# Bouncing six of eight attention chunks through DRAM, and moving small work between engines

### What does this kernel compute?

```python
def _L1_gnn_ref(x, S, W, U):          # x (4096, 256), S = adj (4096, 4096)
    S = S + jnp.eye(n, dtype=S.dtype)
    h = x @ W
    scores = h @ U @ h.T
    mask = S > 0
    scores = jnp.where(mask, scores, -jnp.inf)
    att = jax.nn.softmax(scores, axis=-1)
    att = att * mask.astype(att.dtype)
    S_tilde = S * att
    return S_tilde @ h
...
    x = _layernorm(x + _L1_gnn_ref(x, adj, L1_gnn_W, L1_gnn_U), axis=-1)
```

### What was edited?

In every four chunks, one (0 and 4 of a tile) is transposed by TensorE and three take the way through DRAM, instead of two and two. The ring in DRAM has six slots instead of four, the returned parts have two buffers instead of one, the steps of the TensorE transposes and the value products move by one (`PE_AV` 10 to 11, `DMA_PARTS` 13 to 14, `DMA_AV` 14 to 15), and the order of issue on SyncE is rewritten. GpSimd adds the identity only to the chunk that holds the tile's diagonal and otherwise only increments a semaphore, for which its loop is unrolled into bodies with fixed columns. The last step of the layer norm, subtract and scale, goes from one VectorE instruction to two on ScalarE, with a new small VectorE instruction for the negated mean. Core of the diff:

```diff
     PPB = BODY // 2
     Q = 4
     B = P // Q
-    Z = 4
-    BY_PE, BY_DMA = 0, 1
-    PE_AV, DMA_FLIP, DMA_PARTS, DMA_AV = 10, 8, 13, 14
+    BOUNCED = 3
+    Z = 6
+    DPB = BODY // 4 * BOUNCED
+    TURN_LAGS = {2: 10, 5: 9}
+    PE_AV, DMA_FLIP, DMA_PARTS, DMA_AV = 11, 8, 14, 15
...
-        flip = sb("flip_parts", [P, 2, CH], F32R)
+        flip = sb("flip_parts", [P, 2, 2, CH], F32R)
         flip_raw = sb("flip_raw", [P, 2, CH], F32)
         q = sb("q", [P, FT, 2, 2 * P], F32R)
-        strip = sb("strip", [P, (2 * NC - 1) * P], BF16)
...
         def slot(a):

-            return NC if a == 2 * NC - 1 else a % NC
+            return NC if a == NC else a % NC
...
         def of_pe(s, back):

-            return (s - back) % 2 == BY_PE
-
-        def nth(k, s, back):
-
-            return PPB * k + (s - back) // 2
+            return (s - back) % 4 == 0
+
+        def nth_pe(k, s, back):
+
+            return BODY // 4 * k + (s - back) // 4
+
+        def nth_dma(k, s, back):
+
+            return DPB * k + BOUNCED * ((s - back) // 4) + (s - back) % 4 - 1

...
+            def bounce_out(k, a):
+
+                m = nth_dma(0, a, 0)
+                sp.wait_ge(flipped, DPB * k + m + 1)
+                sp.dma_start(z_dram[m % Z, :, :], adj[:, a, :]).then_inc(z_out[m % Z], 16)
+
+            def bounced(k, m):
+
+                sp.wait_ge(z_out[m % Z], 16 * (DPB // Z * k + m // Z + 1))
+
+            def bounce_in(k, m, row_sent=None):
+
+                if not is_static(k) or DPB * k + m >= 2:
+                    sp.wait_ge(flipped_lo, DPB * k + m - 1)
+                bounced(k, m)
                 for b in range(Q):
-                    if turnover and b == Q - 1:
-                        sp.wait_ge(out_sent[j // 4], 16 * k)
-                    sp.dma_start(flip_raw[b * B:(b + 1) * B, j % 2, :].rearrange("k (a e) -> k a e", a=Q),
-                                 z_dram[j % Z, :, :].rearrange("(a k) (b e) -> b k a e", a=Q, b=Q)[b])\
-                        .then_inc(z_back[j % 2], 16)
-
-            def eight(k):
-                for j in range(PPB):
-                    i = PPB * k + j
-                    turnover = j in (2, 6) and (not is_static(k) or k >= 1)
-                    bounce_out(k, j)
-                    if not is_static(k) or 1 <= i < PAIRS - PPB + 1:
-                        sp.wait_ge(weighted, 2 * i)
-                        adj_load(i + PPB - 1, (j - 1) % PPB)
-                    bounce_in(k, j, turnover)
+                    if row_sent is not None and b == Q - 1:
+                        sp.wait_ge(out_sent[row_sent], 16 * k)
+                    sp.dma_start(flip_raw[b * B:(b + 1) * B, m % 2, :].rearrange("k (a e) -> k a e", a=Q),
+                                 z_dram[m % Z, :, :].rearrange("(a k) (b e) -> b k a e", a=Q, b=Q)[b])\
+                        .then_inc(z_back[m % 2], 16)
+
+            def next_pair(k, j, m):
+
+                if not is_static(k) or k + 1 < NT // 2:
+                    bounced(k, m)
+                    adj_load(PPB * k + PPB + j, j)
+
+            def body(k):
+                later = not is_static(k) or k >= 1
+                for g in range(BODY // 4):
+                    m, turnover = BOUNCED * g, later and g % 2 == 0
+                    bounce_out(k, 4 * g + 1)
+                    if later or g >= 1:
+                        bounce_in(k, m - 1)
+                    bounce_out(k, 4 * g + 2)
+                    next_pair(k, 2 * g, m)
                     if turnover:
-                        x1_load(2 * k + j // 4, j // 4)
-                    if j in (1, 5) and (not is_static(k) or k >= 1):
-                        store(2 * k - 2 + j // 4, j // 4)
-
-            eight(0)
+                        store(2 * k - 2 + g // 2, g // 2)
+                    bounce_out(k, 4 * g + 3)
+                    bounce_in(k, m)
+                    next_pair(k, 2 * g + 1, m + 2)
+                    bounce_in(k, m + 1, g // 2 if turnover else None)
+                    if turnover:
+                        x1_load(2 * k + g // 2, g // 2)
+
+            body(0)
             with sp.Fori(1, NT // 2 - 1) as k:
-                eight(k)
-            eight(NT // 2 - 1)
+                body(k)
+            body(NT // 2 - 1)
+            bounce_in(NT // 2 - 1, DPB - 1)
...
+            def ready(k, s, ahead, lowest):
+
+                p, lowest, s = k + (s + ahead) // BODY, lowest + (s + ahead) // BODY, (s + ahead) % BODY
                 u, c = s // NC, s % NC
+                first = TPB // 2 * c
                 pool.wait_ge(adj_in[s // 2], 16 * (p + 1))
-                col = s * CH + (p % 2) * (2 * P) + u * P
-                off = (NC - 1 - c) * P + (p // 2) * P
-                at = adj[:, :, :].rearrange("p c n -> p (c n)")[:, ds(col, P)]
-                nc.gpsimd.tensor_tensor(at, at, strip[:, ds(off, P)], ALU.add).then_inc(diag_added, 1)
-
-            def step(k, s):
+                if first <= lowest < first + TPB // 2:
+                    at = adj[:, :, :].rearrange("p c n -> p (c n)")[:, ds(s * CH + (2 * (p - first) + u) * P, P)]
+                    nc.gpsimd.tensor_tensor(at, at, ident[:, :], ALU.add).then_inc(adj_ready, 1)
+                else:
+                    if first <= lowest + TPB // 2 < first + TPB // 2 or (c == 0 and lowest >= 4):
+                        pool.wait_ge(adj_ready, BODY * p + s)
+                    pool.sem_inc(adj_ready, 1)
+
+            def step(k, s, lowest):
                 if live(k, s, 8):
                     t = BODY * k + s - 8
                     a = (s - 8) % BODY
                     pool.wait_ge(exp_done, t + 1)
                     nc.gpsimd.tensor_tensor(pm[:, slot(a), :], pm[:, slot(a), :], adj[:, a, :], ALU.mult)\
                         .then_inc(weighted, 1)
+                if not of_pe(s, DMA_PARTS) and live(k, s, DMA_PARTS):
+                    b = nth_dma(0, s, DMA_PARTS) % 2
+                    pool.wait_ge(flipped_hi, nth_dma(k, s, DMA_PARTS) + 1)
+                    nc.gpsimd.tensor_tensor(by_run(flip[:, b, LO, :]), raw_runs(b),
+                                            by_run(flip[:, b, HI, :]).bitcast(F32),
+                                            ALU.subtract).then_inc(flipped_lo, 1)
                 if live(k, s, -AHEAD):
-                    diag(k, s, AHEAD)
-                if not of_pe(s, DMA_PARTS) and live(k, s, DMA_PARTS):
-                    i = nth(k, s, DMA_PARTS)
-                    b = (s - DMA_PARTS) // 2 % 2
-                    pool.wait_ge(flipped_hi, i + 1)
-                    nc.gpsimd.tensor_tensor(by_run(flip[:, LO, :]), raw_runs(b), by_run(flip[:, HI, :]).bitcast(F32),
-                                            ALU.subtract).then_inc(flipped_lo, 1)
+                    ready(k, s, AHEAD, lowest)
...
             for s in range(AHEAD):
-                diag(0, s, 0)
-            walk(pool, step)
+                ready(0, s, 0, 0)
+            for k in range(4):
+                for s in range(BODY):
+                    step(k, s, k)
+            for first in range(4, NT // 2 - 2, 2):
+                with pool.Fori(first, first + 2) as k:
+                    for s in range(BODY):
+                        step(k, s, first)
+            for k in range(NT // 2 - 2, NT // 2 + 2):
+                for s in range(BODY):
+                    step(k, s, k)

...
+                lag = TURN_LAGS.get(s % NC)
+                if lag and live(k, s, lag):
+                    e = nth_pe(k, s, lag)
                     act.wait_ge(turn_done, e + 1)
                     if not is_static(k) or e >= 1:
                         act.wait_ge(pe_av_done, e)
                     nc.scalar.activation(turned[:, HI, :], turnP[:, :], ACT.Copy).then_inc(turned_hi, 1)
                 if not of_pe(s, DMA_PARTS) and live(k, s, DMA_PARTS):
-                    i = nth(k, s, DMA_PARTS)
-                    j = (s - DMA_PARTS) // 2 % PPB
-                    uses = (PPB // 2) * k + ((s - DMA_PARTS) // 2) // 2
-                    act.wait_ge(z_back[j % 2], 16 * Q * (uses + 1))
-                    if not is_static(k) or i >= 1:
-                        act.wait_ge(dma_av_done, i)
-                    nc.scalar.activation(by_run(flip[:, HI, :]), raw_runs(j % 2), ACT.Copy).then_inc(flipped_hi, 1)
+                    i, m = nth_dma(k, s, DMA_PARTS), nth_dma(0, s, DMA_PARTS)
+                    act.wait_ge(z_back[m % 2], 16 * Q * (DPB // 2 * k + m // 2 + 1))
+                    if not is_static(k) or i >= 2:
+                        act.wait_ge(dma_av_done, i - 1)
+                    nc.scalar.activation(by_run(flip[:, m % 2, HI, :]), raw_runs(m % 2), ACT.Copy)\
+                        .then_inc(flipped_hi, 1)
+                if s % NC == 2 and of_tile(k, s, 3):
+                    n, r = 2 * k + s // NC - 3, 1 - s // NC
+                    act.wait_ge(nmean_ready, n + 1)
+                    act.wait_ge(rstd_ready, n + 1)
```

(105 more changed lines are left out.)

### What did one profiled run look like?

The page is one execution under the profiler, slowest core; times in us unless marked ns, Lnnn a source line. Parts: engine busy times, 40 slices in busy tenths (PEclk is TensorE's granted clock), DMA queues, the critical chain, the costliest instruction groups (busy, mean ns, idle before and its releaser), DMA issues. The chain is left out here.

```text
span 1699.5 us, 28711 instructions
## 1 busy us (share of the span) xinstructions
PE 1647.4 (97%) x8272; PEld 1375.7 (81%) x8272; DVE 1091.8 (64%) x2484; ACT 755.1 (44%) x1462; POOL 654.2 (38%) x715
## 2 busy tenths in 40 slices
PE   8999999999999999999889999999999999999996
PEld 6888888888888888888768888888888888888875
DVE  5555445555565666656666777777776777776774
ACT  5555444445543444434424434434444444444443
POOL 0000000000000000000257777777787787787785
PEclk9999999999999999999999999999999999999998
DMA  7655555556555555556555555555555555555542
GB/s 285 216 201 193 185 189 187 178 194 217 192 191 188 203 204 200 188 192 204 179 182 167 166 186 169 170 179 168 174 181 163 179 172 171 181 170 172 180 154 91
DMA packets 173561, 312.80 MB, mean 184 GB/s; under 512 B 19280, under 2 KB 101200, under 8 KB 173520
## 3 DMA queue, kind: packets, MB, share of 16 engines
q1 hardware_dynamic: 166608, 299.70, 53.8%
q10 hardware_dynamic: 6912, 12.59, 2.0%
HBM read 261.88 MB, written 50.33 MB: 184 GB/s over the span
## 5 line engine op out<-in xcount | busy, mean ns | idle before, releaser
L423 DVE TENSOR_TENSOR adj_parts<-adj_raw,adj_parts 128x512 fp32r<-128x512 f32 x512 | 349.9, 691 | 305.1 <-ACT adj_parts L275 304.5
L275 ACT ACTIVATE adj_parts<-adj_raw 128x512 fp32r<-128x512 f32 x512 | 320.9, 631 | 390.0 <-PE aggP L561 380.5
L914 POOL TENSOR_TENSOR pm<-pm,adj 128x512 f32<-128x512 f32 x256 | 343.4, 1342 | 187.3 <-ACT pm L969 187.2
L252 POOL TENSOR_TENSOR rstd<-veps,neg_half 128x1 f32<-128x1 f32 x32 | 18.0, 563 | 803.1 <-DVE veps L506 803.1
L1059 DVE CUSTOM_DVE_ANT_0 pm<-scoreP,bias 128x512 f32<-128x512 f32 x256 | 176.2, 688 | 143.9 <-PE scoreP L1101 142.4
L976 ACT ACTIVATE turned<-turn_att 128x512 fp32r<-128x512 f32 x128 | 76.8, 600 | 344.4 <-PE turn_att L1143 344.4
L969 ACT ACTIVATE pm<-pm,nmax 128x512 f32<-128x512 f32 x256 | 182.6, 714 | 99.4 <-DVE nmax L1068 99.4
L1116 PE MATMUL accP<-node_x,flip_parts 128*128 128x512 f32 x512 | 198.5, 421 | 22.3 <-POOL flip_parts L922 22.2
L559 PE MATMUL aggP<-adj_parts,node_x 128*128 128x512 f32 x512 | 201.6, 394 | 7.8 <-DVE adj_parts L423 7.8
L1099 PE MATMUL scoreP<-node_h,q 128*128 128x512 f32 x512 | 202.6, 396 | 1.2 <-DVE q L994 1.2
L559 PE MATMUL aggP<-adj_parts,node_h 128*128 128x512 f32 x512 | 202.3, 395 | 0.0
(11 more groups left out here) (140 smaller groups left out, 2803.3 us busy)
## 6 DMA issues: line engine op xcount, KB each, us to landing
adj_raw<-adjT SPq DMA_DIRECT2D x256, 512.0 KB, 3.4
adj<-adjN SPq DMA_DIRECT2D x128, 512.0 KB, 3.5
zd<-adj SPq DMA_DIRECT2D x128, 256.0 KB, 2.1
flip_raw<-zd SPq DMA_DIRECT2D x512, 64.0 KB, 2.1
src_raw<-xT SPq DMA_DIRECT2D x8, 512.0 KB, 4.1
h1T<-outT ACTq DMA_DIRECT2D x8, 512.0 KB, 3.6
src_raw<-h1T SPq DMA_DIRECT2D x8, 512.0 KB, 5.2
rows<-x_rows SPq DMA_DIRECT2D x32, 128.0 KB, 3.9
```

The costliest lines, as they stand in the source:

```text
L275: return nc.scalar.activation(out, value, ACT.Copy)
L423: return nc.vector.tensor_tensor(out, value, high.bitcast(F32), ALU.subtract)
L914: nc.gpsimd.tensor_tensor(pm[:, slot(a), :], pm[:, slot(a), :], adj[:, a, :], ALU.mult)\
```

### What were the times without the change?

| | |
|---|---|
| time, median of 3 runs | 1701.12 us (1699.87 to 1702.44) |
| the profiled execution | 1701.33 us, its span in the profile 1699.5 us |
| PE busy | 1647.4 us, 97% of the span |
| PEld busy | 1375.7 us, 81% |
| DVE busy | 1091.8 us, 64% |
| ACT busy | 755.1 us, 44% |
| POOL busy | 654.2 us, 38% |
| 1200 to 1300 us (attention): PE, DVE, ACT, POOL busy | 98.09, 73.03, 42.50, 78.02 us; DMA share 0.54 |
| TensorE's granted clock from 1200 to 1300 us | 1.00 of full speed |

### Did it help?

Run time went up by 3.1%.

The changed kernel takes 1754.38 us (median of 4 runs, 1750.13 to 1757.23) against 1701.28 us: a ratio of 1.031, 95% interval 1.0285 to 1.0336. It is 53 us slower, outside the predicted range and on the other side.

A forecast was written before the change was run, and what follows sets the result against it. The prediction took TensorE to bound the attention stage, busy 98.09 of 100 us. From 1701 us, minus 36 for removed transposes, plus 4 at the kernel's end, it made 1669 us, range 1645 to 1700 us (8 times in 10).

The forecast's parts named there:

- TensorE's saved transposes: Attention stage, TensorE: transposes of 64 of 256 chunks removed, about 4 x 0.14 = 0.56 us each, 36 us saved.
- a longer end: End of the kernel: one more DRAM trip in line, read 2.1, copy about 0.6, GpSimd 1.34 us; estimated 4 us added.
- TensorE's own idle time is small; I let it neither shrink nor grow: Attention stage: TensorE idles 5.7 us in 300 us, all behind GpSimd's low part of a returned chunk; taken as unchanged.
- the mask lies off the path: Attention stage: row scaling and mask were taken to lie off the path; no time was given for them.
- for GpSimd I had 19.2 us a tile: GpSimd per tile of 8 chunks: 19.9 us before, 19.2 after, in a tile shortening from 25.5 to about 24.4 us.
- The danger I named: DRAM trips fall behind, SyncE issuing in order; TensorE waits 1 us more per four chunks: +64 us, about 1733; slower 0.13.

### Why was the prediction wrong?

The forecast was 1669 us: TensorE's saved transposes take 36 us off, a longer end adds 4 us. Measured were 1754 us.

**Main cause.** The change made TensorE wait, by the order in which the other engines do their work after a tile's last mask. Two moves in the diff do it together: VectorE's low part of a TensorE-transposed chunk was moved from the front of its step to behind a 32x32 transpose, a mask and a mask bias, and TensorE's transpose of chunk 0 was moved one step later. With only the first put back the kernel took 1688.7 us, 66 us less; with only the second put back 1694.6 us, 60 us less. With either one alone in it the changed kernel is faster than the one before (ratios 0.9944 and 0.9916), and only with both is it slower; a kernel with neither was not run, so what each costs by itself is open. With both, chunk 0's low part ended 11.2 us after the tile's last mask (6.5 us before the change, 9.0 us with the low part in front, 7.8 us with the transpose put back). TensorE waited 0.97 us a tile for it, and 1.49 us before chunk 2 against 0.68 us at the like place before the change. The two waits feed each other: the first alone, 0.97 us in 32 tiles, is 31 us, but with the low part in front the second fell too, to 0.64 us a tile. By which links it fell was not measured one by one. One more order belongs to it: with ScalarE's copy and GpSimd's low part of the returned chunk 2 put ahead of a new tile's first exponential and product, the wait before chunk 2 fell to 0.12 us and the kernel took 1720.2 us, 34 us less.

**The step that failed** is "TensorE's own idle time is small; I let it neither shrink nor grow", with its companion that the mask lies off the path. That idle time grew from 0.68 to 2.46 us a tile. I compared busy sums per engine, and they were near enough: for GpSimd I had 19.2 us a tile, and 220.1 us in the 11.1 tiles of a 300 us stretch make 19.8 us, of a tile of 27 us, so GpSimd was not the limit. But the kernel before already left TensorE idle for 0.68 us a tile at the end of a chain: last mask, maximum, exponential, product, low part. What is put into such a chain can come out as a wait of TensorE. The change puts two low parts of 1.35 us ahead of GpSimd's third product of a tile where there was one, and VectorE's 32x32 transpose, which waits for that product, ahead of the low part that TensorE needs. This order had to be priced, not only the sums.

**The danger I named was the wrong one.** I feared the trips through DRAM: too few landing buffers and SyncE's stores held up behind reads. The waits were there in the trace (SyncE waited for GpSimd 174 us of 700, though 122 us before the change as well), as were slower reads (2.7 us to land, not 2.1, and 4 x 0.45 us to issue, which I had left out). But with a third landing buffer, for which one of the two mask buffers was given up, SyncE's wait before a read fell from 136 to 55 us and the kernel took 1770.7 us. With one more step for the trip it took 1737.6 us, with both 1728.8 us. So more room for the trip gained 17 and 26 us in that order of work, and neither run came back to the 1701 us of the kernel before; with the low part in front, the same two buffers and the same lag ran at 1688.7 us. Where the trips did hold TensorE up it was through the order: with the returned chunk ahead of exponential and product and the transpose of chunk 0 put back, each copy of chunk 2 began 0.1 us after its read had landed, the product behind it came late, and the kernel took 1700.3 us where 1670 to 1690 us were expected. The longest wait of an off-path queue does not tell what it costs: TensorE's wait for VectorE was only 21 us of 700 in the same list, and moving back the four lines behind it gave 66 us.

**The transposes' price was too high.** I took a chunk's four weight loads of 0.14 us each as its cost. Where nothing waits, the next instruction starts 0.35 us after the first of the four (1317.82 to 1318.17 us), so 64 chunks are worth about 22 us, not 36. With the low part in front, the time from the first mask to the last was 781.1 us instead of 804.2 us, 23 us less for 256 chunks.

**The end of the kernel** costs 8.2 us more, not 4: from the last mask to the end 36.7 us before, 44.9 us after and 45.0 us with the low part in front. It explains most of why the fastest variant gains 14 us and not 23.

**The clock.** From 900 to 1500 us TensorE's granted clock was 0.97 to 0.98 after and 1.00 before; it is a mean of stretches at full speed (2.4 GHz) and at half (1.2 GHz), in which a 512-column matmul took up to 632 ns instead of 395. The matmuls cost an estimated 0.46 us a tile by it, about 15 us in all. With the low part in front, and TensorE waiting 0.64 us a tile, it was back at 1.00 from 1000 to 1500 us. That fits a consequence of the waits, but it is not shown: with one more step for the trip TensorE still waited 2.06 us a tile, and the clock was 1.00 there too.

The side parts, identity once per tile and row scaling on ScalarE, did not cause the loss: put into the kernel before by themselves, they took it to 1697.0 us.

### What carries over to other kernels?

Where in-order engines pass a tile round, price the order inside each engine's step, not only the sums: list for the busiest engine where it waits, and follow each of these waits back through every instruction that stands ahead of the one it needs. In a large change, read also the lines that only move code; here four moved lines were worth 66 us, more than all that the change was for. The longest wait in the list is a suspect and no more; a run that shortens it and changes as little else as possible tells whether the time follows.

### What did the runs show of the hardware?

VectorE's mask bias has two durations for the same shape. Two neighbouring ones in the kernel after, the second with GpSimd's products running beside it (1303.63 to 1306.36 us), the first with GpSimd idle for most of its time:

```profile
1302.03 0.42 DVE L1050 TENSOR_SCALAR bias<-adj 128x512 bf16<-128x512 f32 x1
...
1303.63 2.73 POOL L938 TENSOR_TENSOR pm<-pm,adj 128x512 f32<-128x512 f32 x2
...
1303.72 1.48 DVE L1050 TENSOR_SCALAR bias<-adj 128x512 bf16<-128x512 f32 x1
```

The mean of all 256 rose from 659 to 772 ns with the change, and it stood ahead of the low part. The Trainium skill, "SBUF — State Buffer", section "Who interferes with whom", says that a VectorE instruction of this kind in a two-port mode and a GpSimd instruction take a shared pair of ports as an exclusive lock, so that the later one waits for the whole of the other. The trace agrees in that the second bias took 1.06 us longer than the first, beside GpSimd instructions of 1.3 to 1.4 us; no run here separated the two engines.

Reads back from DRAM (64 KB each) landed after 2.1 us before, 2.7 us after and 3.1 us in the fastest variant, the one with VectorE's low part in front, with the DMA share at 0.55, 0.66 and 0.74. The lines of the kernel after and of that variant, 1200 to 1500 us:

```profile
flip_raw<-zd SPq DMA_DIRECT2D x264, 64.0 KB, 2.7
```

```profile
flip_raw<-zd SPq DMA_DIRECT2D x288, 64.0 KB, 3.1
```

The time did not follow it. But in that variant ScalarE waits for these reads more than for anything else, 165.8 us of 700, and it copies four of a tile's six returned chunks 0.1 to 0.2 us after they have landed (chunk 2 of the kernel after: 2.4 us). So there the trips may be the next limit, which no run took away:

```profile
ACT flip_parts L1010 <- DMA flip_raw<-zd: 165.8, 99, 4.3
```
